# A graph-attention and mixture-of-experts kernel: how the first stage finds each node's last edge, the order of its Q, K and V products, and the layout of the gate logits

### What does this kernel compute?

```python
def _L0_gnn_ref(x, edge_index, edge_attr, Wq, Wk, Wv, We, Wo, bo):
    Q = (x @ Wq).reshape(N, NUM_HEADS, HEAD_DIM)
    K = (x @ Wk).reshape(N, NUM_HEADS, HEAD_DIM)
    V = (x @ Wv).reshape(N, NUM_HEADS, HEAD_DIM)
    src, tgt = (edge_index[0], edge_index[1])
    Q_src = Q[src]
    K_tgt = K[tgt]
    V_tgt = V[tgt]
    scale = jnp.float32(HEAD_DIM ** (-0.5))
    score = (Q_src * K_tgt).sum(axis=-1) * scale + edge_attr @ We
    m = jax.ops.segment_max(score, tgt, num_segments=N)
    ex = jnp.exp(score - m[tgt])
    den = jax.ops.segment_sum(ex, tgt, num_segments=N)
    attn = ex / den[tgt]
    agg = jax.ops.segment_sum(attn[:, :, None] * V_tgt, tgt, num_segments=N)
    out = agg.reshape(N, HIDDEN) @ Wo + bo

def _L0_ffn_ref(x, W1, b1, Wg, bg, Wd, bd):
    H = jax.nn.gelu(xf @ W1 + b1, approximate=False)
    probs = jax.nn.softmax((H @ Wg + bg) / TEMP, axis=-1)
    assign = jnp.argmax(probs, axis=-1)
```

### What does the change do?

In the first stage every row of `dst` is assigned to the nodes whose last edge lies in it by a 0/1 matrix (`sel`), and a bfloat16 matmul with it, in a high and a low part of `dst`, puts each node's row into PSUM, where VectorE counts as before; the 25 indirect loads and the store of `dst` that they read are gone. The layer norm is applied by ScalarE, all Q products come first, then the counting and the K products; the turned, normalised x is kept, and V is formed from it in the softmax stage. In the gate stage the eight logits of each k-block go to one of four ranges of partitions in PSUM (0, 32, 64, 96), and the final turn of the logits becomes a matmul with a 0/1 matrix (`fold`) that adds the four.

```diff
-        n_sb = sb(top, "n_sb", [P, T, D])
+        n_rows = sb(top, "n_rows", [128, T, D])
+        n_sb = n_rows[0:P]
+        nT = n_rows[:].rearrange("p t d -> p (t d)")[:, 0:T * KD * P].rearrange("p (n c) -> p n c", c=P)
...
                 load_x(0, s_x0)
-                for n, w in enumerate((L0_gnn_Wq, L0_gnn_Wk, L0_gnn_Wv)):
-                    sp.dma_start(w_qkv[:, :, n * D:(n + 1) * D], w.rearrange("(k p) d -> p k d", p=128)).then_inc(s_w0, 16)
-                sp.wait_ge(s_dstf, 1)
-                sp.dma_start(dst_rows, dst_f[:]).then_inc(s_dstst, 16)
+                sp.dma_start(w_qk[:, :, 0:D], L0_gnn_Wq.rearrange("(k p) d -> p k d", p=128)).then_inc(s_w0, 16)
+                for i in range(1, NG):
+                    load_x(i, s_xr[i - 1])
+                sp.dma_start(w_qk[:, :, D:2 * D], L0_gnn_Wk.rearrange("(k p) d -> p k d", p=128)).then_inc(s_w0, 16)
...
+
+                def store_q(i):
+                    sp.wait_ge(s_q0e, i * G + G + 2)
+                    for a, b in HALVES:
+                        sp.dma_start(rows_of_tiles(q_rows)[a:b, i * G:(i + 1) * G, :], x0[a:b, i * G:(i + 1) * G, :]).then_inc(s_qst, 16)
+
+                store_q(0)
+                store_q(1)
+                for i in range(2, NG):
+                    store_q(i)
...
-                pool.wait_ge(s_part, 1)
-                pool.wait_ge(s_dstst, 16)
-                for t in range(T):
-                    if t == T - G:
-                        pool.wait_ge(s_rowu, 1)
-                    nc.gpsimd.indirect_dma_start(out=rows[:, t // G % (NG - 1), t % G, :], out_offset=None, in_=dst_rows,
-                                                 in_offset=bass.IndirectOffsetOnAxis(ap=part_i[:, t:t + 1], axis=0))\
-                      .then_inc(s_group[t // G], 16)
 
                 pool.wait_ge(s_pos, 1)
                 for t in range(T):
                     if t % G == 0:
-                        pool.wait_ge(s_klo, t // G + 2)
+                        pool.wait_ge(s_klo, t // G + 1)
                     nc.gpsimd.indirect_dma_start(out=k_rows, out_offset=bass.IndirectOffsetOnAxis(ap=pos_i[:, t:t + 1], axis=0),
                                                  in_=k3[:, t].rearrange("p c d -> p (c d)"), in_offset=None).then_inc(s_kst, 16)
                 pool.wait_ge(s_kst, 16 * T)
...
+                def apply_norm(i):
+
+                    act.wait_ge(s_rstd, i + 1)
+                    for t in range(i * G, (i + 1) * G):
+                        last = nc.scalar.activation(x0[:, t, :], x0[:, t, :], ACT.Identity, bias=shift0[:, t:t + 1],
+                                                    scale=rstd0[:, t:t + 1])
+                    last.then_inc(s_n0, 1)
...
+                def fetch_queries(i):
+
+                    for t in range(i * G, (i + 1) * G):
+                        act.wait_ge(s_q0, t + 1)
+                        nc.scalar.activation(x0[:, t, :], psQ[0:P, t % 2, 0:D], ACT.Copy, scale=DH ** -0.5).then_inc(s_q0e, 1)
...
+                def turn_normed(i):
+
+                    pe.wait_ge(s_n0, i + 1)
+                    if i:
+                        pe.wait_ge(s_t0, i)
+                    turn_tiles(pe, psT, x0[:, i * G:(i + 1) * G, :]).then_inc(s_tr0, 1)
+
+                def product(t, bank, at):
+
+                    for k in range(KD):
+                        last = nc.tensor.matmul(psQ[0:P, bank, 0:D], nT[:, t * KD + k, :], w_qk[:, k, at:at + D],
+                                                start=(k == 0), stop=(k == KD - 1))
+                    return last
+
+                def queries(i):
+
+                    pe.wait_ge(s_t0, i + 1)
+                    for t in range(i * G, (i + 1) * G):
+                        pe.wait_ge(s_q0e, t + 1)
+                        product(t, t % 2, 0).then_inc(s_q0, 1)
+
+                def keys(i):
+
+                    for t in range(i * G, (i + 1) * G):
+                        pe.wait_ge(s_k0e, t + 1)
+                        product(t, t % 2, D).then_inc(s_k0, 1)
+
+                def dst_rows(i):
+
+                    for t in range(i * G, (i + 1) * G):
+                        pe.wait_ge(s_rowe, t + 1)
+                        at = sel[:, t * P:(t + 1) * P]
+                        nc.tensor.matmul(psR[0:P, t % 2, 0:J], at, dst_h[:], start=True, stop=False)
+                        nc.tensor.matmul(psR[0:P, t % 2, 0:J], at, dst_l[:], start=False, stop=True)
+                        nc.tensor.matmul(psR[0:P, t % 2, J:J + 1], at, p_num[:], start=True, stop=True).then_inc(s_row, 1)
+
+                pe.wait_ge(s_const, 5)
...
+                turn_normed(0)
+                pe.wait_ge(s_w0, 32)
+                for i in range(NG):
+                    if i + 1 < NG:
+                        turn_normed(i + 1)
+                    queries(i)
+                pe.wait_ge(s_sel, 1)
+                pe.wait_ge(s_num, 2)
+                dst_rows(0)
+                dst_rows(1)
+                pe.wait_ge(s_q0e, T + 2)
+                keys(0)
+                for i in range(2, NG):
+                    dst_rows(i)
+
...
                 for u in range(G):
                     last = nc.tensor.transpose(psP[0:ET, u * NK:(u + 1) * NK], src_gf[:, u * ET:(u + 1) * ET], ident[0:NK, 0:NK])
                 last.then_inc(s_srcT, 1)
-                products(1)
-
+                keys(1)
                 pe.wait_ge(s_end, 1)
                 pe.wait_ge(s_srck, 1)
                 nc.tensor.matmul(psP[0:P, 0:T], shift[:], end_f[:], start=True, stop=True)
                 nc.tensor.matmul(psP[0:P, T:2 * T - 1], wrap[:], end_f[:, 0:T - 1], start=True, stop=True).then_inc(s_shift, 1)
-                products(2)
-
+                keys(2)
                 pe.wait_ge(s_deg, 1)
                 nc.tensor.matmul(psP[0:P, 0:T], before[0:P, 0:P], has_in[:], start=True, stop=True)
                 nc.tensor.matmul(psP[0:P, T:2 * T], ones[0:P, 0:P], has_in[:], start=True, stop=True).then_inc(s_degpre, 1)
-                with pe.Fori(3, NG) as i:
-                    products(i)
+                for i in range(3, NG):
+                    keys(i)
...
+                def deviations(a, b):
...
+                def ends(i):
+
+                    for t in range(i * G, (i + 1) * G):
+                        v.wait_ge(s_row, t + 1)
+                        nc.vector.tensor_scalar(below[:, t % G, :], psR[0:P, t % 2, 0:J], node_f[:, t:t + 1], 0.0, ALU.is_le, ALU.add,
+                                                accum_out=end_f[:, t:t + 1])
+                        link(nc.vector.tensor_copy(part_n[:, t:t + 1], psR[0:P, t % 2, J:J + 1]))
+                        v.sem_inc(s_rowe, 1)
...
+                deviations(0, 1)
...
+                deviations(1, 3)
+                deviations(3, NG)
+                v.wait_ge(s_num, 2)
+                link(nc.vector.tensor_scalar(sel[:], node_row[:], prev_f[:, 0:1], None, ALU.is_ge))
+                nc.vector.scalar_tensor_tensor(sel[:], node_row[:], dst_f[:, J - 1:J], sel[:], ALU.is_lt, ALU.mult)
+                link(nc.vector.tensor_scalar(dst_hi[:], dst_i[:], 7, 7, ALU.logical_shift_right, ALU.logical_shift_left))
+                link(nc.vector.tensor_copy(dst_h[:], dst_hi[:]))
+                link(nc.vector.tensor_tensor(dst_l[:], dst_f[:], dst_h[:], ALU.subtract))
+                v.sem_inc(s_sel, 1)
...
+                v.wait_ge(s_const, 10)
+                ends(0)
+                ends(1)
+                second_part(0)
+                for i in range(2, NG):
+                    ends(i)
+                nc.vector.scalar_tensor_tensor(end_f[:], part_n[:], float(J), end_f[:], ALU.mult, ALU.add).then_inc(s_end, 1)
+                third_part(0)
+                v.wait_ge(s_srcT, 1)
+                nc.vector.tensor_copy(src_t[0:ET, 0:NK], psP[0:ET, 0:J].rearrange("p (u k) -> p k u", u=G)).then_inc(s_srck, 1)
+                degrees()
+                second_part(1)
+                third_part(1)
+                places()
+                for i in range(2, NG):
                     second_part(i)
-                    if i == 0:
...
+                act.dma_start(w_v[:], L0_gnn_Wv.rearrange("(k p) d -> p k d", p=128)).then_inc(s_wv, 16)
+                act.sem_inc(s_v0e, 2)
+                for t in range(T):
+                    act.wait_ge(s_v0, t + 1)
+                    nc.scalar.activation(v_sb[:, t, :], psV[0:P, t % 2, 0:D], ACT.Copy).then_inc(s_v0e, 1)
                 for h in range(H):
...
             def _(pe):
+                pe.wait_ge(s_wv, 16)
+                for t in range(T):
+                    pe.wait_ge(s_v0e, t + 1)
+                    for k in range(KD):
+                        last = nc.tensor.matmul(psV[0:P, t % 2, 0:D], nT[:, t * KD + k, :], w_v[:, k, :],
+                                                start=(k == 0), stop=(k == KD - 1))
+                    last.then_inc(s_v0, 1)
...
-            logitsT = sb(st, "logitsT", [X, N_NODES])
```

(209 more changed lines are left out.)

67 lines of the change are left out of this document (22 added, 45 removed).

### What did one profiled run look like?

The page is one execution under the profiler, slowest core; times in us unless marked ns, Lnnn a source line. Parts: engine busy times, 40 slices in busy tenths (PEclk is TensorE's granted clock), DMA queues, the critical chain, the costliest instruction groups (busy, mean ns, idle before and its releaser), DMA issues. The chain is left out here.

```text
span 2573.1 us, 36837 instructions
## 1 busy us (share of the span) xinstructions
PE 1501.0 (58%) x8905; PEld 1231.4 (48%) x8906; DVE 1129.5 (44%) x2738; ACT 759.5 (30%) x1808; POOL 1103.9 (43%) x1149
## 2 busy tenths in 40 slices
PE   6617888888842889599920000000027739999992
PEld 3305666666632555499910000000016639999991
DVE  6516777777757511311153333333345851212113
ACT  2315556555520333234410000000001213343440
POOL 4156777777721200122206777777760002222220
PEclk9857778878865999799965555555558659999996
DMA  6167555555552000366645666666640129999997
GB/s 176 48 144 178 154 154 157 154 154 154 153 123 62 21 20 10 107 202 197 196 115 180 208 211 207 207 205 206 210 152 8 50 93 343 336 346 342 327 343 188
DMA packets 265946, 439.97 MB, mean 171 GB/s; under 512 B 36936, under 2 KB 204504, under 8 KB 265783
## 3 DMA queue, kind: packets, MB, share of 16 engines
q1 hardware_dynamic: 203427, 289.63, 35.1%
q0 software_dynamic: 56368, 146.82, 19.6%
q10 hardware_dynamic: 6116, 3.13, 0.7%
HBM read 347.85 MB, written 91.58 MB: 171 GB/s over the span
## 5 line engine op out<-in xcount | busy, mean ns | idle before, releaser
L1687 POOL DMA_INDIRECT fr<-f_rows,src_s x420 | 404.5, 963 | 183.5 <-issue 117.1
L698 POOL DMA_INDIRECT qr<-q_rows,src_s x420 | 405.7, 966 | 159.8 <-issue 121.1
L1970 PE MATMUL psO<-acc,carry_on 128*125 128x256 f32 x50 | 23.1, 647 | 612.8 <-DVEq L1866 600.1
L1707 DVE SCALAR_TENSOR_TENSOR acc<-acc,same,fr 128x256 f32<-128x256 f32 x420 | 203.9, 485 | 335.7 <-DMA fr<-f_rows,src_s 286.9
L1970 PEld LDWEIGHTS psO<-acc,carry_on 128*125 128x125 f32 x50 | 15.7, 327 | 619.8 <-DVEq L1866 600.5
L793 PE MATMUL psK<-kp,oh_k 126*128 x1680 | 306.8, 349 | 0.0
L793 PEld LDWEIGHTS psK<-kp,oh_k 126*128 126x128 bf16 x1680 | 204.8, 122 | 93.3 <-issue 10.2
L1508 PEld LDWEIGHTS m1psH<-m1xT,m1w 128*128 128x128 f32 x1792 | 211.2, 194 | 2.8
L1508 PE MATMUL m1psH<-m1xT,m1w 128*128 128x128 f32 x1792 | 211.4, 277 | 0.0
L1520 PE MATMUL m1psY<-m1w,m1hT 128*128 128x256 f32 x896 | 203.9, 381 | 2.1 <-DMA m1b<-in_L_ffn_b_dram 1.8
L1488 ACT ACTIVATE m1hT<-m1psH,m1par 128x128 f32<-128x128 f32 x448 | 128.0, 368 | 251.5 <-PE m1psH L1508 251.5
(11 more groups left out here) (429 smaller groups left out, 2389.1 us busy)
## 6 DMA issues: line engine op xcount, KB each, us to landing
m1w<-in_L_ffn_W_dram SPq DMA_DIRECT2D x112, 1024.0 KB, 7.6
run_rows<-acc SPq DMA_DIRECT2D x84, 640.0 KB, 3.5
m0w<-in_L_ffn_Wd_dram SPq DMA_DIRECT2D x32, 1024.0 KB, 5.5
loc<-locals_ SPq DMA_DIRECT2D x85, 157.5 KB
ea<-in_edge_attr_dram SPq DMA_DIRECT2D x84, 140.0 KB
yt<-y SPq DMA_DIRECT2D x15, 560.0 KB
m1b<-in_L_ffn_b_dram SPq DMA_DIRECT2D x56, 128.0 KB, 8.9
qr<-q_rows,src_s POOLq DMA_INDIRECT x420
```

The lines of the kernel that those rows point to most:

```text
L698: nc.gpsimd.indirect_dma_start(out=qr[:, g, u, :], out_offset=None, in_=q_rows, in_offset=bass.IndirectOffsetOnAxis(ap=src_s[:, g, u:u + 1 ...
L1687: nc.gpsimd.indirect_dma_start(out=fr[:, g, u, :], out_offset=None, in_=f_rows, in_offset=bass.IndirectOffsetOnAxis(ap=src_s[:, g, u:u + 1 ...
L1707: ins = nc.vector.scalar_tensor_tensor(acc[:, g, u, :], acc[:, n // G % GI, n % G, :], same[:, bass.ds(i * GI * G + g * G + u, 1)], fr[:, ...
```

### How fast was the old version?

| | before |
|---|---|
| time, median of 3 runs | 2590.65 us (2589.32 to 2593.04) |
| time of the profiled execution | 2574.81 us |
| its span | 2573.1 us |
| busy PE, matmul | 1501.0 us (58%) |
| busy DVE | 1129.5 us (44%) |
| busy ACT | 759.5 us (30%) |
| busy POOL | 1103.9 us (43%) |

### Faster or slower?

Change in run time: -1.0%.

The kernel after takes 2559.71 us (median of 4 runs, 2555.95 to 2564.29), the kernel before 2589.99 us (median of 4, 2581.09 to 2593.04). The ratio is 0.9898 with a 95% interval of 0.9875 to 0.992, so 21 to 32 us are gained. The profiled executions took 2556.52 and 2574.81 us and differ by 18 us only: the one of before was quicker than each of its timed runs.

What follows compares the result with a forecast made beforehand. First stage bound by the places, gate stage by TensorE. Terms: -9 (places) +1 (V's loads) -20 (gate logits) +4 (fold) = -24 us, giving 2567 us; range 2548 to 2586 us.

Steps and rivals of the forecast that it cites:

- its 9 us: First stage: the stores of K begin some 9 us earlier because the places come earlier; the stores' length stays.
- 20 us less 4 us for the fold: Gate stage: five blocks save 4 us each, 20 us; the 25 fold matmuls cost about 4 us more than the turns.
- The step that failed there: Gate logits: each float32 matmul is a pair in one column range, only neighbours overlap; block from 8.58 to about 4.6 us.
- The full overlap: Rival, gate logits: four ranges side by side, block about 2.5 us, 30 us in all, time 2557 us; chance one in three.
- the indirect loads were rightly said to be off the path: First stage: the wait that ends last is the places, not the 25 indirect loads, the last issued at 71.07 us.
- the last Q product near 50 us: First stage, after the change: Q is estimated done near 50 us, before the 25 counts.
- the ends at 85: First stage: 25 counts of about 1.1 us, 27 us, plus the first K group, about 8 us; ends known near 85 us.
- the places at 110 us: First stage: two more K groups, put ahead of the places by the new order, delay them to about 110 us.
- V in the softmax stage: Softmax stage: 100 matmuls of 0.385 us, about 39 us, in TensorE's idle gap of 43.86 us; free but for about 1 us.
- the 1 us that was set for its loads: Softmax stage: forming V there costs about 1 us of load traffic.

Runs made afterwards that it cites:

- the ranges in pairs: The kernel after with the ranges taken in the order 0, 0, 1, 1, 2, 2, 3, 3 instead of 0, 1, 2, 3 twice; 2564.05 us (one execution).

### Why was the prediction right, and where its terms were not?

**The time.** 2567 us was forecast, 2559.71 us measured against 2589.99 us before: the direction was right. The sum, 24 us, was right in part by errors that offset each other: the first stage gave none of its 9 us, and the gate stage gave 19.6 us where 20 us less 4 us for the fold were set. With the gate stage's start 1.6 us later that makes 18 us in the two profiles. That the timed medians lie 30 us apart, on the other side of the forecast, is in part luck: the kernel before took a median of 2582.14 us in thirteen later runs, against 2589.99 us in the four that were compared with the kernel after.

**The main cause of the gain is the gate block.** The eight logits of a k-block are a matmul with 8 columns of weights (128x8 in the profile), where the hidden layer has 128, and 8 partitions of PSUM as its output. Put in four ranges of 32 columns, which are the four ranges of partitions of the diff, the matmuls run side by side: one block of a group of nodes takes 2.29 us instead of 8.58, and over five groups 31.4 us go. That it is the running side by side was shown by the same block in one range (8.58 us) and in two (4.38 us). With the gate part alone put into the kernel before, it is 0.5 to 0.94% faster (2561.86 against 2582.14 us); with the gate part alone taken out of the kernel after, it can't be told from the kernel before (ratio 0.9987, 0.9966 to 1.0007).

**The step that failed there** was the belief that a float32 matmul, recorded as two matmuls in one range, holds up what follows, so that only neighbours of different ranges overlap and the block falls to 4.6 us. The full overlap, named as a rival at 2.5 us, with one chance in three, is what happened. With the ranges ordered so that four records that follow each other share one, the block still took 2.31 us, where waiting in order would have made some 7.0 us (an estimate from the 0.268 us of one record in one range): TensorE starts a matmul of a free range past one that waits. The Trainium skill, "TensorE: Matmul & The Clock Gate", Part 3, gives 2.38 times for three column groups; the trace agrees in kind, with 1.96 times for two and 3.75 for four. The same part says that a weight load overlaps matmuls in flight only when their row groups differ; the trace does not agree: here all loads use all 128 rows, and the 32 loads of a block, 0.085 to 0.09 us each and some 2.8 us together, lie with its matmuls in the 2.29 us.

**What the gate stage gave back.** From its first turn to the routing the stage took 205.4 us before and 185.9 us after, 19.6 us less, not 31.4. The final matmul that adds the four ranges took 9.25 us where the turns took 2.96, 6.3 us against the 4 us of the forecast. It owes much of this to the clock: its first 1.6 us ran at a granted clock of 0.98, the other 7.6 us at 0.50, while the turns of before ran at 1.00 but for their last 0.3 us. At the pace of the first stretch the 50 records would take some 5.4 us (an estimate: 15 records in 1.63 us), 2.5 us more than the turns. The five hidden layers took 93.7 us instead of 90.2, and the five projections 28.2 instead of 26.4: 5.2 us together, at a lower granted clock (a hidden layer of 18.7 us at a mean of 0.91, one of 17.0 us at 1.00; a projection of 6.16 us at 0.73, one of 4.58 us at 1.00). Such slower hidden layers occur in every profile, and their number goes with the gate block: two or three of five in the three kernels whose block takes 8.58 us (before, gate part taken out, one range), three with two ranges, four with the ranges in pairs, five in all three with four ranges in turn. Why the shorter block brings them is not shown.

**The first stage: the indirect loads were rightly said to be off the path, and the time of the places was wrong.** The forecast put the last Q product near 50 us, the ends at 85 and the places at 110 us. The counts began at 68.7 us, the ends were complete at 98.2, the places at 121.2 us (119.6 us before). The steps after Q took no longer than forecast (30 us to the ends where 35 were set, 23 us to the places where 25 were); the term that was mis-sized is the time to the last Q product, 68.2 us instead of an estimated 50 that rested on no row. ScalarE has the norm to apply, the turned tiles to fetch and the Q products to fetch, and it and TensorE wait for each other in turn, so that a group takes 10.2 us, of which ScalarE works 5.8. TensorE's program holds the counts until the last Q product, while VectorE is idle for 30.3 us, though the 0/1 matrix and both parts of `dst` had been ready since 35.8 us. With the counts moved between the Q products, and on VectorE ahead of its work on K, the ends came at 82.7 us, the second stage began 16.8 us earlier than in the kernel after, and the kernel took 2544.04 us against 2582.14 us before, a ratio of 0.9841. So the place of the counts in the program took the gain of the first stage away. Whether the loads, in as good an order, would have done as well as the matmul was not tested.

**V in the softmax stage** was rightly put at next to nothing, in a gap of TensorE of 43.9 us. The forecast set 39 us for its work, 100 recorded matmuls of 0.385 us each; but the records overlap, and the row that gives the 0.385 us has 23.8 us of busy time for all 100. They took 24.1 us here and ended 6.25 us before TensorE was wanted. From the end of TensorE's work before the gap to that point it was 43.9 us before, 44.0 us after, and 44.1 us in the kernel with the gate part alone, which forms no V there; so no cost of V is shown, nor the 1 us that was set for its loads.

**What stays open.** The timed ratio says 21 to 32 us, the two profiles 18 us; the two parts measured alone add up to 22 us by their ratios, with wide intervals. A small gain of the first stage's part in the timed runs is not excluded.

### What carries over to other kernels?

A matmul with few columns of weights can leave room beside it on TensorE; spread over four 32-column ranges, 32 recorded matmuls took 2.29 us instead of 8.58, in either order of the ranges, but the matmul that adds the ranges up afterwards must be priced too, and at the clock that it will get (9.25 us for 25 small ones, most of it at a granted clock of 0.50, where the turns had taken 2.96).

When a slow load is replaced by work on an engine, look at where that work stands in the engine's program: here it stood behind five groups of other work that it did not need, and moving it gave 15 us that the replacement alone did not.

### What was not expected of the hardware?

A float32 matmul, two records in the same range of columns, costs next to nothing of the overlap: four ranges gave 3.75 times of a possible 4, and the order of the ranges changed the block from 2.29 to 2.31 us only.
